# Wider pair products, node steps four steps later, and a bias added on GpSimd in one more stage of a graph network kernel

### What is the reference?

```python
def _L0(h, w, src, dst, W1, b1, W2):
    m = concatenate([h[src], w], axis=1)
    tmp = relu(m @ W1.T + b1)
    h_N = segment_sum(tmp, dst, 100000)
    return relu(concatenate([h, h_N], axis=1) @ W2.T)

def _conv(x, src, dst, Wq, bq, Wk, bk, Wv, bv, Ws, bs):      # one of 3 layers
    logits = sum((x @ Wq + bq)[dst] * (x @ Wk + bk)[src], -1) / sqrt(128)
    m = segment_max(logits, dst); e = exp(logits - m[dst])
    alpha = e / maximum(segment_sum(e, dst)[dst], 1e-16)
    return segment_sum(alpha[:, None] * (x @ Wv + bv)[src], dst) + x @ Ws + bs

x = layernorm(x + _L0(x, edge_attr_3, src, dst, W1, b1, W2))
h = x
for l in range(3):                        # relu between the layers, none after the last
    h = _conv(h, src, dst, Wq[l], bq[l], ...)
return layernorm(x + h)
```

### What does the change do?

The correction product of a layer takes two chunks at once: the rows of `ends` for the even and the odd chunk of a pair lie in different rows, and one product with 258 columns takes the place of two with 129. The transfers that fill `ends` and `fixes` are split into even and odd chunks, four instead of two a tile. The node steps of the output stage come four steps later, and the stage has four more steps. In the destination stage GpSimd adds the last layer's bias to the node tiles, as it did in the source stage, and TensorE's bias product for these tiles goes; `last_bias` gets memory of its own.

```diff
-OUT_LAST = NT + B_LAST - 2
+OUT_LAST = NT + B_LAST + 2
 OUT_STEPS_AT = list(range(OUT_LAST + 1 - (DENSE_TILES + 10 - OUT_NODES), OUT_LAST + 1))
...
+def dst_bias_tile(i):
+
+    return DST_NODES + node_count(FIRST, i - NT - 1, dst_nodes) - 4 if dst_nodes(i) else None
+
+
 POOL_BIAS = [bias_step(i) - 4 for i in range(1, NT - 3) if bias_step(i) is not None]
+POOL_BIAS += [dst_bias_tile(i) for i in range(4, NT) if dst_bias_tile(i) is not None]
...
+        last_bias = sb("last_bias", [P, D])
...
-        ends = sb("ends", [ROWS, 2, T], BF16)
+        ends = sb("ends", [ROWS, 2, J // 2, P], BF16)
...
-        last_bias = phase("last_bias", [P, D])
...
+        def pair_part(rows, m):
+
+            return rows.rearrange("r (q m f) -> r q m f", q=J // 2, m=2)[:, :, m]
+
...
-            for i in range(OUT_FIRST, NT + B_LAST + 1):
+            for i in range(OUT_FIRST, OUT_LAST + 1):
...
-                        sp.dma_start(ends[FIX:2 * FIX, k, :], tail_d[:, t * T:(t + 1) * T].broadcast_to([FIX, T])).then_inc(
-                            fix_in[k], 16)
-                        sp.dma_start(fixes[FIX:2 * FIX, k, :], fix_d[l][:, t * J * (D + 1):(t + 1) * J * (D + 1)]).then_inc(
-                            fix_in[k], 16)
+                        for m in range(2):
+                            sp.dma_start(ends[(m + 1) * FIX:(m + 2) * FIX, k], pair_part(tail_d[:, t * T:(t + 1) * T].broadcast_to(
+                                [FIX, T]), m)).then_inc(fix_in[k], 16)
+                            sp.dma_start(pair_part(fixes[(m + 1) * FIX:(m + 2) * FIX, k], m),
+                                         pair_part(fix_d[l][:, t * J * (D + 1):(t + 1) * J * (D + 1)], m)).then_inc(fix_in[k], 16)
...
                 rows_in(t, 0, x, dst_all, tg_in)
+                m = dst_bias_tile(t)
+                if m is not None:
+                    gp.wait_ge(pe_x1T, count(0, m))
+                    gp.tensor_tensor(x1[:, m % 4], x1[:, m % 4], last_bias[:, :].unsqueeze(1).broadcast_to([P, J, D]), ALU.add
+                                     ).then_inc(pool_biased, 1)
                 for j in range(1, J):
                     gp.wait_ge(t_v[2], (t - 4) * 5 + (2, 3, 5)[j - 1])
                     rows_in(t, j, x, dst_all, tg_in)
...
-                        for j in range(J):
-                            nc.tensor.matmul(ps[j // 2][:, j % 2, :], ends[:, k, j * P:(j + 1) * P],
-                                             fixes[:, k, j * (D + 1):(j + 1) * (D + 1)], start=j % 2 == 0, stop=False)
+                        for n in range(2):
+                            nc.tensor.matmul(bank[3 + n][:, 0:2 * (D + 1)], ends[:, k, n, :],
+                                             fixes[:, k, n * 2 * (D + 1):(n + 1) * 2 * (D + 1)], start=True, stop=False)
```

More of the change, by code:

```diff
@@ L1395, in layer_step @@
                         t, k = i - 2, i % 2
-                        pe.wait_ge(fix_in[k], slot_count(in_slot(2, k, l, 32), t, k, 2, 32))
+                        pe.wait_ge(fix_in[k], slot_count(in_slot(2, k, l, 64), t, k, 2, 64))
                         if t:
```

### What did one profiled run look like?

The page is one execution under the profiler, slowest core; times in us unless marked ns, Lnnn a source line. Parts: engine busy times, 40 slices in busy tenths (PEclk is TensorE's granted clock), DMA queues, the critical chain, the costliest instruction groups (busy, mean ns, idle before and its releaser), DMA issues. The chain is left out here.

```text
span 2295.2 us, 52437 instructions
## 1 busy us (share of the span) xinstructions
PE 2070.7 (90%) x14258; PEld 1643.4 (72%) x14258; DVE 2028.8 (88%) x9888; ACT 1684.3 (73%) x3960; POOL 1392.8 (61%) x1424
## 2 busy tenths in 40 slices
PE   5999999999999999898998989989998988779993
PEld 4788888877788887676766667665677666677773
DVE  6989999989999999988888788877899988999994
ACT  2788888887888888865656766556766756788884
POOL 5777777631777777256773276771465653277546
PEclk7999999999999999999999999999999999999996
DMA  5687777765666666456987567886555545566542
GB/s 119 183 225 219 219 212 214 215 199 154 180 192 188 186 190 171 127 162 180 250 237 209 167 177 211 246 235 188 153 174 160 161 143 153 152 197 196 180 151 93
DMA packets 532745, 422.72 MB, mean 184 GB/s; under 512 B 51113, under 2 KB 459477, under 8 KB 532455
## 3 DMA queue, kind: packets, MB, share of 16 engines
q1 hardware_dynamic: 488119, 330.32, 49.2%
q0 software_dynamic: 43904, 88.44, 14.4%
q10 hardware_dynamic: 432, 0.60, 0.1%
HBM read 225.97 MB, written 194.74 MB: 183 GB/s over the span
## 5 line engine op out<-in xcount | busy, mean ns | idle before, releaser
L1023 POOL DMA_INDIRECT er<-u,slot_rows x588 | 569.1, 968 | 431.8 <-issue 302.9
L489 ACT ACTIVATE ob<-zb,fbias,ri 128x128 f32<-128x128 f32 x784 | 320.9, 484 | 2.5 <-DMA out_rows<-ob 2.5
L1153 POOL DMA_INDIRECT out_rows<-hT,logit_c x196 | 199.4, 1017 | 160.0 <-issue 158.5
L1036 POOL DMA_INDIRECT found_rows<-table_d,chunk_i x196 | 185.2, 945 | 154.0 <-DVE chunk_i L1712 59.0
L583 DVE TENSOR_SCALAR x<-yb,mv,ri 128x128 f32<-128x128 f32 x784 | 236.9, 370 | 0.0
L772 DVE SCALAR_TENSOR_TENSOR g1T<-bseg,g1T,bank 128x128 f32<-128x128 uint8 x567 | 196.2, 346 | 44.6 <-PE bank L1420 21.5
L1023 POOL DMA_INDIRECT er<-in_x,dst_all x196 | 195.0, 995 | 63.7 <-issue 46.8
L1023 POOL DMA_INDIRECT er<-in_x,src_all x196 | 187.7, 958 | 75.8 <-issue 35.5
L455 ACT ACTIVATE xT<-bank 128x512 f32<-128x512 f32 x196 | 116.4, 594 | 147.0 <-PE bank L385 137.0
L403 PEld LDWEIGHTS bank<-ws_s,h2T 128*128 128x128 f32 x1568 | 209.1, 196 | 7.4
L416 PE MATMUL bank<-w2a_s,xT 128*128 128x128 f32 x1568 | 209.2, 277 | 3.2 <-DVE ri L564 3.2
(11 more groups left out here) (263 smaller groups left out, 5603.4 us busy)
## 6 DMA issues: line engine op xcount, KB each, us to landing
xr<-in_x SPq DMA_DIRECT2D x196, 256.0 KB
u<-e SPq DMA_DIRECT2D x196, 256.0 KB
out_rows<-ob SPq DMA_DIRECT2D x196, 256.0 KB
hs_d<-er SPq DMA_DIRECT2D x147, 256.0 KB
u<-r SPq DMA_DIRECT2D x98, 256.0 KB, 3.8
hr<-hs_d SPq DMA_DIRECT2D x98, 256.0 KB, 3.5
bseg<-seg_d SPq DMA_DIRECT2D x147, 128.0 KB
msg_d<-mrow SPq DMA_DIRECT2D x49, 256.0 KB
```

What stands on the lines that cost most here:

```text
L489: op = nc.scalar.activation(ob[:, k, j, :], zb[:, u % 4, j, :], ACT.Identity, scale=ri[:, u % 4, 0, j:j + 1], bias=fbias[:, u % 4, j:j + 1])
L1023: gp.indirect_dma_start(er[:, t % 4, j, 0:D], None, rows, bass.IndirectOffsetOnAxis(ids[:, t * J + j:t * J + j + 1], 0)).then_inc(done[t % ...
L1036: gp.indirect_dma_start(found_rows[:, k, j, :], None, table_d, bass.IndirectOffsetOnAxis(chunk_i[:, PAIR * r + j:PAIR * r + j + 1], 0)).th ...
L1153: gp.indirect_dma_start(out, bass.IndirectOffsetOnAxis(scat_all[:, t * J + j:t * J + j + 1], 0), hT[:, t * T + j * P:t * T + (j + 1) * P], ...
```

### How long did it take before?

| what | value |
|---|---|
| median of 3 runs (lowest to highest) | 2293.38 us (2293.27 to 2297.69) |
| profiled execution, its own time | 2297.01 us |
| span of its profile | 2295.2 us |
| busy: PE, DVE, ACT, POOL | 2070.7 (90%), 2028.8 (88%), 1684.3 (73%), 1392.8 (61%) us |
| indirect DMAs issued by GpSimd, 560 to 940 us | 180 gathers (L1023) and 94 lookups (L1036) |
| last normalised rows of the last edge tile (ACT hT L1457) | 2268.20 + 1.55 us |

### Faster or slower?

The edit cost 1.8% of the run time.

The changed kernel takes 2331.01 us (median of 4 runs, 2327.83 to 2342.54), the kernel before 2294.36 us beside it. By these medians it is slower by some 37 us; the ratio on record is 1.0176, with a 95% interval of 1.0149 to 1.0203. The profiled execution took 2327.83 us, with a span of 2326.0 us. It is the fastest of its four runs, and the profiled execution of the kernel before (2297.01 us) lies near the upper end of its own, so the two traces are 30.8 us apart and not 37.

A forecast was written before the change was run, and what follows sets the result against it. TensorE was taken as busiest in the layers, VectorE in the destination stage with GpSimd's queue becoming full, and GpSimd's scatters as trailing at the end; 2293.4 - 16 + 8 - 4 = 2281 us, range 2264 to 2302.

The forecast's parts named there:

- The additions load GpSimd's queue, 8 us lost.: Destination stage: 36 additions put 41 us into GpSimd's queue with some 35 us left, making gathers late; 8 us lost.
- the case put forward for the other side: GpSimd without slack stretches destination steps, 30 us or more lost; VectorE hides most pair gain; about 2312 us; slower: 0.23.
- Pair products save 27 us of TensorE, 16 us in the end.: Layers: two double-width products replace four per tile, saving some 27 us of TensorE over 147 tiles; 16 us reach the end.
- the price of the narrow product: Layers: four narrow correction products per tile were taken to cost about 4 x 102 ns, 49.3 us for 484.
- The price of the wide product: Layers: two correction products of double width per tile were taken to keep about 0.22 us.
- Node steps four later, 4 us gained.: End of kernel: later node steps shrink GpSimd's scatter queue, but the last scatter waits for a node store; 4 us gained.

### Why was the prediction wrong?

**The main cause.** GpSimd's additions in the destination stage cost all of the loss: with them taken out alone the kernel took 2282.25 us instead of 2331.01, and the stage ended at 965.5 us instead of 1013.3. They cost it on VectorE. In a stage where VectorE is busy 387.7 of 400.4 us, an addition of 1.28 us stops some of VectorE's instructions until it ends: `fbias`, an instruction on four elements a partition, 0.15 us by itself, took 1.29 us in the median, and the busy time of VectorE grew by 46.1 us for a stage 47.9 us longer. With an indirect gather in the place of each addition `fbias` was back at 0.155 us. The Trainium skill, page "SBUF — State Buffer", section "SBUF: two separate sides", calls the port pair that VectorE and GpSimd share "an exclusive lock, not a bandwidth split", and counts among the instructions that need it those with two inputs in SBUF while GpSimd reads SBUF. The trace agrees: `fbias` reads only SBUF and ended with the addition, and the statistics, with one input, kept 0.85 us beside it.

**"The additions load GpSimd's queue, 8 us lost."** This is the step that failed. It saw GpSimd as the payer, by the 41 us that the additions put into a queue with some 35 us of room, and VectorE only as the engine that hides TensorE's gain. That the additions hold up VectorE was not in the sum, nor in the case put forward for the other side, which had the full queue lose 30 us or more and came to 2312 us. The row that would have told it stood in the trace of the kernel before, in the source stage, where GpSimd made the same additions already:

```profile
L519 DVE SCALAR_TENSOR_TENSOR fbias<-mv,ri 128x4 f32<-128x4 f32 x40 | 21.7, 543 | 0.0
```

There `fbias` has a mean of 543 ns, in the destination stage of the same trace 150 ns. Read one by one, each of the 34 additions of that source stage held up one VectorE instruction.

**The queue itself** was under-sized too. With one indirect gather in the place of each addition, VectorE's instructions kept their length and the stage was still 29.4 us longer, with TensorE waiting 28.0 us for gathers. The kernel then took 2312.33 us, close to the 2312 us of the case put forward for the other side. That case does not describe the changed kernel all the same, whose trace shows no wait of TensorE for these gathers. So the two costs do not add up there; that GpSimd has time enough once VectorE's steps are stretched is a reading of the traces. With one gather left out of each step that has an addition, and the additions where the change puts them, the kernel took 2342.83 us. With the same gathers left out and the additions moved to a place where VectorE mostly takes the statistics for its normalisations, it took 2282.74 us.

**"Pair products save 27 us of TensorE, 16 us in the end."** The layers took 7.9 us less in the changed kernel and 4.8 us less with the additions undone, a third to a half of the 16. The term that failed is the price of the narrow product. It was read as busy time divided by count, 4 x 102 ns a tile, but products overlap: narrow ones start 60 ns apart, and four of them put the main product off by 239 ns, not 408 (medians of 147 tiles). The price of the wide product was right: they start 114 ns apart, as the forecast 0.11 us has it, and two of them put the main product off by 227 ns. So pairing saved 12 ns a tile, 1.8 us in all (36.2 to 34.4 us over 147 tiles). A further 8.7 us came off the main products behind them, whose busy time fell from 168.2 to 159.5 us; why was not tried. TensorE gained about 10.6 us in these products instead of 27.

**"Node steps four later, 4 us gained."** The time behind the last correction product fell by 6.9 us (7.8 with the additions undone), of which 5.4 us lie behind the moment when the last edge tile's rows are ready (25.4 us to the end before, 20.0 after). As foretold, the queue of scatters behind that moment shrank, from 17 to 3.9 us, and the last tile's scatters waited for a node store, 2.8 us. That later node steps would slow the last edge steps was not seen: from the last correction product to that moment it took 329.6 us before and 328.1 after. No run undid the node steps alone, so that the gain is theirs is argued from the place where it lies.

**The sum.** Foretold were -16 + 8 - 4 = -12 us. In the traces the pieces are -2.3 and -7.9 (up to and in the layers), +47.9 and -6.9, together +30.8 us of span. Without the additions the kernel took 2282.25 us, close to the predicted 2281, but that is luck: the two gains came to 11.2 us there instead of 20, and the missing 9 us are about the 8 us of loss that fell away with the additions.

### What carries over to other kernels?

Before work moves from a waiting engine to GpSimd, ask what VectorE does at that very moment: an elementwise instruction on GpSimd can stop VectorE until it ends, and where VectorE sets the pace the cost can come to its length times its count (here 36 x 1.28 = 46 us, and VectorE was busy 46.1 us longer). Look for it as a tiny VectorE instruction with a long duration, and in stages that already run such a mix. Placing it over instructions that it does not stop (here statistics) avoids most of that, if GpSimd's queue has room to be on time. Moved there with the queue full, the additions still made the stage 31.6 us longer; with 36 gathers left out as well, the stage ended 1.7 us earlier than before the change. And take a product's price from the distance between starts: busy time divided by count was 102 ns where the products started 60 ns apart.

### What did the runs show of the hardware?

GpSimd's addition (two inputs and an output of 128x512 f32 in SBUF) stopped some of VectorE's instructions and not others. `fbias` went from 0.15 to as much as 1.9 us, `matched` (128x128, two row inputs) from 327 to 395 ns in the mean and `x` (128x128, one row input and two values a partition) from 351 to 416, while the statistics went from 273 to 278 ns.

In the changed kernel 35 of 36 additions held up exactly one VectorE instruction, to 0.03 us (`fbias`), 0.10 (`x`) or 0.16 (`matched`) after the addition's recorded end. Some of the held instructions had begun before the addition's recorded start, `x` by up to 0.7 us and `fbias` by up to 0.58 us, so that an instruction could be held longer than the 1.28 us of the addition.

Taking work away from an engine off the critical path made the kernel slower: 2342.83 us with one gather left out of each step that has an addition, against 2331.01. VectorE was held up no longer in all, but waited 12.9 us more, mostly for TensorE. The reason stays open.

Products of 96 rows in bf16 started 114 ns apart with 258 columns and 60 ns apart with 129 (medians of 147 tiles): it went by columns, not by products.
